# Another order for the first tiles, FFN taps in pairs (left, left, right, right), and a fourth FFN1 bank for the first 36 steps

### Which function is being tuned?

```python
xn = _layernorm(x)                          # 4 x 8192 tokens, D = 1024
# attention branch: GLU, a 15-tap filter over time (16 heads), projection
h = xn @ W1 + b1                            # D -> 2 D
a, g = split(h);  y = a * sigmoid(g)
conv = depthwise(y, softmax(conv_shared_weight))
attn = conv @ W2 + b2
# FFN branch: ternary weights, 8-bit rows, hidden size 4096
act_quant(x)    = clip(round(x * 127/max|x|), -128, 127) * max|x|/127   # per token
weight_quant(w) = clip(round(w / mean|w|), -1, 1) * mean|w|
h = act_quant(xn) @ weight_quant(w1).T
h = silu(depthwise 3 taps over time(h, conv_w) + conv_b)
ffn = act_quant(h) @ weight_quant(w2).T
out = x + attn + ffn
```

### What was edited?

In the first tiles: the order of the loads of x and W1 is another; the filter is computed, stored and read back earlier; the even pieces of W1's second set and all of W2 are cast by GpSimd instead of VectorE and ScalarE; ScalarE casts pieces 5 and 7 of the second set before it copies tile 3; the layer norm's small scratch has four slots instead of two, and `ln_b` of tile 3 stands before `ln_a` of tile 4. The background work on the FFN weights starts at tile 4 instead of 3, takes 5 or 6 units a tile instead of 5, and ends one tile earlier; the ternary units begin at tile 18 instead of 19, so that 4 instead of 8 are left for the second phase, and these stand at steps 7, 11, 15, 19 instead of 4 to 11. The first two windows of FFN1 are loaded during tiles 24 and 28 instead of after the last tile. In the second phase VectorE does the taps of two steps as left, left, right, right, and FFN1 rotates over four PSUM banks until step 36 and over three from there on (the fourth is then a bank of FFN2); the middle taps have four buffers.

```diff
+WIDE = 36
+def f1_slot(k):
+    return k % 4 if k < WIDE else k % 3
+def f1_free(k):
+    prev = [m for m in range(max(0, k - 7), k) if f1_slot(m) == f1_slot(k)]
+    return prev[-1] + 1 if prev else 0
...
-SUM_AT = 18
-QU_FROM = 19
+SUM_AT = 17
+QU_FROM = 18
...
 def mu_step(p):
-    return {3: 1, 4: 3}.get(p, 5)
+    return {4: 4, 15: 5}.get(p, 5 + p % 2)
...
+LEFT_AT = [7 + 4 * i for i in range(len(LEFT))]
...
-    lnc = sa("lnc", [128, 2 * 24])
+    lnc = sa("lnc", [128, 4 * 24])
-    tapA = sf("tapA", [128, 3 * WIN])
+    tapA = sf("tapA", [128, 4 * WIN])
-    f1bank = [bk[0], bk[1], bk[2]]
+    f1bank = [bk[0], bk[1], bk[2], bk[3]]
...
     def sp(e):
         sp_x(e, 0)
+        sp_x(e, 1)
         w1_load(e, 0, 0)
-        sp_x(e, 1)
-        w1_load(e, 0, 2)
-        w1_load(e, 0, 4)
         sp_x(e, 2)
-        w1_load(e, 0, 6)
+        for kc in range(2, KC, 2):
+            w1_load(e, 0, kc)
...
         e.dma_start(out=scr_n[0], in_=zrow).then_inc(d_z, 16)
-        sp_n(e, 0)
         e.wait_ge(v_f, 1)
...
         sp_x(e, 4)
-        sp_n(e, 1)
+        sp_n(e, 0)
         for kc in range(4):
             w2_load(e, kc)
+        sp_n(e, 1)
...
+            if p in (24, 28):
+                e.wait_ge(d_z, 16)
+                e.wait_ge(d_n[0], 16 * 3)
+                e.wait_ge(d_n[1], 16 * 3)
+                sp_win(e, (p - 24) // 4)
...
-        sp_win(e, 0)
-        sp_win(e, 1)
...
+    def pool_w1(e, kc):
+        e.wait_ge(d_w1[1][kc], 16)
+        e.tensor_copy(W1s[:, kc * E2:(kc + 1) * E2].rearrange("p (h c) -> p h c", h=2)[:, :, 512:1024],
+                      land[KC + kc].rearrange("p (h c) -> p h c", h=2)).then_inc(p_w1, 1)
+
+    def pool_w2(e, kc):
+        e.wait_ge(d_w2[kc], 16)
+        e.tensor_copy(W2s[:, kc * D:(kc + 1) * D], land[kc]).then_inc(p_w2, 1)
...
         pool_rstd(e, 2)
+        for kc in range(0, KC, 2):
+            pool_w1(e, kc)
...
         for p in range(3, NT):
             pool_rstd(e, p)
+            if p in (5, 6):
+                for kc in range(4 * (p - 5), 4 * (p - 4)):
+                    pool_w2(e, kc)
...
     def pe_f1(e, k):
-        bank = f1bank[k % 3]
+        bank = f1bank[f1_slot(k)]
-        if k >= 3:
-            e.wait_ge(v_Y, k - 2)
+        if f1_free(k):
+            e.wait_ge(v_Y, f1_free(k))
...
-            if is_conv(p):
+            if is_conv(p) and p != SUM_AT:
                 pe_conv(e, p, 0)
...
             pe_bias(e, p)
+            if p == SUM_AT:
+                e.wait_ge(v_qs, 1)
+                pe_conv(e, p, 0)
...
         act_sig(e, 2, 0)
+        act_w1(e, 1, (5, 7))
         act_xb(e, 3)
-        act_w1(e, 1, (5, 7))
...
-            if p == 3:
-                for kc in range(KC):
-                    e.wait_ge(d_w2[kc], 16)
-                    e.activation(W2s[:, kc * D:(kc + 1) * D], land[kc], Act.Copy).then_inc(a_w2, 1)
...
-            if 4 <= k < 4 + len(LEFT):
-                act_bg(e, "qu", LEFT[k - 4])
+            if k in LEFT_AT:
+                act_bg(e, "qu", LEFT[LEFT_AT.index(k)])
...
+    def dve_tap_left(e, k):
+        bank, c, A, Y = tap_bufs(k)
         e.wait_ge(a_A, k + 1)
+        e.scalar_tensor_tensor(A, bank[:, 0:WIN], cwc[:, c:c + 1], A, Alu.mult, Alu.add).then_inc(v_B, 1)
+
+    def dve_tap_right(e, k):
+        bank, c, A, Y = tap_bufs(k)
         e.wait_ge(v_B, k + 1)
         if k >= 8 and k % 4 == 0:
             e.wait_ge(a_h, k // 4 - 1)
+        e.scalar_tensor_tensor(Y, bank[:, 2:2 + WIN], cwc[:, c + 2:c + 3], A,
                                Alu.mult, Alu.add).then_inc(v_Y, 1)
...
+        dve_filter(e)
         dve_nT(e, 0)
...
-        dve_filter(e)
+        ln_a(e, 3)
         ln_c(e, 2)
-        dve_w1(e, 1, (0, 2))
         dve_nT(e, 2)
-        ln_a(e, 3)
+        ln_b(e, 3)
         dve_glu(e, 2, 0)
-        dve_w1(e, 1, (4, 6))
+        ln_c(e, 3)
         ln_a(e, 4)
-        ln_b(e, 3)
...
-            if k < STEPS:
-                dve_taps(e, k)
-            if 4 <= k < 4 + len(LEFT):
-                dve_clip(e, "qu", LEFT[k - 4])
+            if k < STEPS and k % 2 == 1:
+                dve_tap_left(e, k - 1)
+                dve_tap_left(e, k)
+                dve_tap_right(e, k - 1)
+                dve_tap_right(e, k)
+            if k in LEFT_AT:
+                dve_clip(e, "qu", LEFT[LEFT_AT.index(k)])
```

More of the change, by code:

```diff
@@ L90, in bg_units @@
 def bg_units(p):
-    if 3 <= p < SUM_AT - 1:
-        i = sum(mu_step(t) for t in range(3, p))
+    if 4 <= p < SUM_AT - 1:
+        i = sum(mu_step(t) for t in range(4, p))
         return [("mu", u) for u in range(i, min(NU, i + mu_step(p)))]
@@ L237, in build_nc @@
     a_w1 = sem("a_W1_cast")
-    a_w2 = sem("a_W2_cast")
     a_xb = sem("a_xn_bf16")
@@ L256, in build_nc @@
     v_w1 = sem("v_W1_cast")
+    p_w1 = sem("p_W1_cast")
+    p_w2 = sem("p_W2_cast")
     v_bn = sem("v_stats")
@@ L417, in pool_rstd @@
     def pool_rstd(e, p):
-        c = (p % 2) * 24
+        c = (p % 4) * 24
         v, y, t = lnc[:, c + 14:c + 15], lnc[:, c + 15:c + 16], lnc[:, c + 16:c + 17]
@@ L500, in w1_cast_wait @@
         if kc % 2 == 0:
-            e.wait_ge(v_w1, 4 * s + kc // 2 + 1)
+            e.wait_ge(p_w1 if s else v_w1, kc // 2 + 1)
         else:
@@ L580, in pe_w2 @@
             if t == 0:
-                e.wait_ge(a_w2, j + 1)
+                e.wait_ge(p_w2, j + 1)
             lhs = convT[:, j * WIN + (t % 2) * 128:j * WIN + (t % 2 + 1) * 128]
@@ L655, in pe @@
                 e.wait_ge(v_sp, 1)
-                e.wait_ge(a_cT, 4 * ((SUM_AT - 2) // 2))
+                e.wait_ge(a_cT, 4 * ((SUM_AT - 3) // 2))
                 for k3 in range(3):
@@ L728, in act_mu @@
         if n == 0:
-            e.wait_ge(v_w1, KC)
+            e.wait_ge(p_w1, KC // 2)
             e.wait_ge(a_w1, KC)
@@ L735, in act_mu @@
             if m == NU - KEPT + 1:
-                e.wait_ge(a_w2, KC)
+                e.wait_ge(p_w2, KC)
             if m < NU + 4:
@@ L792, in act_A @@
         hc = k % HC
-        bank = f1bank[k % 3]
+        bank = f1bank[f1_slot(k)]
         e.wait_ge(t_f1, k + 1)
-        if k >= 3:
-            e.wait_ge(v_Y, k - 2)
-        e.activation(tapA[:, (k % 3) * WIN:(k % 3 + 1) * WIN], bank[:, 1:1 + WIN], Act.Identity,
+        if k >= 4:
+            e.wait_ge(v_Y, k - 3)
+        e.activation(tapA[:, (k % 4) * WIN:(k % 4 + 1) * WIN], bank[:, 1:1 + WIN], Act.Identity,
                      bias=cbc[:, hc:hc + 1], scale=cwc[:, hc * 3 + 1:hc * 3 + 2]).then_inc(a_A, 1)
@@ L830, in act @@
             w1_load(e, 0, kc)
+        act_w1(e, 0, (1,))
         e.wait_ge(v_fs, 1)
@@ L833, in act @@
         act_xb(e, 0)
-        act_w1(e, 0, (1,))
+        act_w1(e, 0, (3,))
         act_xT(e, 0)
-        act_w1(e, 0, (3,))
+        act_w1(e, 0, (5,))
         act_xb(e, 1)
         act_xT(e, 1)
-        act_w1(e, 0, (5, 7))
+        act_w1(e, 0, (7,))
         act_sig(e, 0, 0)
@@ L905, in act @@
                 act_A(e, k)
-            if 4 <= k < 4 + len(LEFT):
-                act_bg(e, "qu", LEFT[k - 4])
-            if k == 4 + len(LEFT):
+            if k in LEFT_AT:
+                act_bg(e, "qu", LEFT[LEFT_AT.index(k)])
+            if k == LEFT_AT[-1] + 2:
                 act_bg_fin(e, NU - 1)
@@ L1072, in dve_scales, with tap_bufs @@
         e.nop().then_inc(v_qs, 1)
[L1074 to L1078, removed]
+    def tap_bufs(k):
+        return (f1bank[f1_slot(k)], (k % HC) * 3, tapA[:, (k % 4) * WIN:(k % 4 + 1) * WIN],
+                y4[:, (k % 8) * WIN:(k % 8 + 1) * WIN])
+    def dve_tap_left(e, k):
+        bank, c, A, Y = tap_bufs(k)
         e.wait_ge(a_A, k + 1)
-        e.scalar_tensor_tensor(A, bank[:, 0:WIN], cwc[:, hc * 3:hc * 3 + 1], A, Alu.mult, Alu.add).then_inc(v_B, 1)
+        e.scalar_tensor_tensor(A, bank[:, 0:WIN], cwc[:, c:c + 1], A, Alu.mult, Alu.add).then_inc(v_B, 1)
+    def dve_tap_right(e, k):
+        bank, c, A, Y = tap_bufs(k)
         e.wait_ge(v_B, k + 1)
@@ L1083, in dve_taps @@
             e.wait_ge(a_h, k // 4 - 1)
-        e.scalar_tensor_tensor(Y, bank[:, 2:2 + WIN], cwc[:, hc * 3 + 2:hc * 3 + 3], A,
+        e.scalar_tensor_tensor(Y, bank[:, 2:2 + WIN], cwc[:, c + 2:c + 3], A,
                                Alu.mult, Alu.add).then_inc(v_Y, 1)
@@ L1150, in dve @@
         ln_a(e, 0)
+        dve_b1_parts(e)
         ln_a(e, 1)
-        dve_b1_parts(e)
         dve_filter_shift(e)
+        ln_a(e, 2)
+        dve_w1(e, 0, (0,))
         ln_b(e, 0)
-        dve_w1(e, 0, (0,))
         ln_c(e, 0)
@@ L1158, in dve @@
         ln_b(e, 1)
-        ln_a(e, 2)
         dve_w1(e, 0, (4, 6))
+        dve_filter(e)
         dve_nT(e, 0)
@@ L1166, in dve @@
         dve_glu(e, 1, 0)
-        dve_filter(e)
+        ln_a(e, 3)
         ln_c(e, 2)
-        dve_w1(e, 1, (0, 2))
         dve_nT(e, 2)
-        ln_a(e, 3)
+        ln_b(e, 3)
         dve_glu(e, 2, 0)
-        dve_w1(e, 1, (4, 6))
+        ln_c(e, 3)
         ln_a(e, 4)
-        ln_b(e, 3)
         dve_glu(e, 0, 1)
-        ln_c(e, 3)
```

(6 more changed lines are left out.)

### Where does the old version spend its time?

How to read it: one execution, slowest core, us unless ns; L and a number is a source line. 1 busy time by engine, 2 the same in 40 slices (tenths; PEclk the granted TensorE clock), 3 DMA queues, 4 the chain that set the end, 5 groups by cost and what they waited for, 6 DMA issues and landing times.

```text
span 1482.5 us, 29884 instructions; the slowest of 8 cores (1477.5 to 1482.5 us)
## 1 busy us (share of the span) xinstructions
PE 1364.3 (92%) x9447; PEld 816.2 (55%) x9447; DVE 1123.9 (76%) x2029; ACT 869.6 (59%) x1256; POOL 437.3 (29%) x505
## 2 busy tenths in 40 slices
PE   3479999999999766999999999999999999999998
PEld 1134545444444444666666666666666666666653
DVE  4456676778885477788888888888888888888883
ACT  3266777478888585555555555555655555555540
POOL 4122122222220002333333433433333333324335
PEclk9789999999999989999999999999999999999999
DMA  9986899525764531221322223214213312322223
GB/s 280 180 270 224 301 310 304 183 100 176 256 238 163 147 98 16 53 63 44 72 83 48 59 72 73 59 45 100 59 44 88 73 44 61 80 63 59 55 74 86
DMA packets 121466, 177.94 MB, mean 120 GB/s; under 512 B 76452, under 2 KB 76624, under 8 KB 121312
## 3 DMA queue, kind: packets, MB, share of 16 engines
q1 hardware_dynamic: 98576, 97.13, 22.3%
q10 hardware_dynamic: 17792, 61.51, 13.1%
q0 software_dynamic: 4944, 17.39, 6.9%
HBM read 132.94 MB, written 43.07 MB: 119 GB/s over the span
## 4 chain that ended last, share of the span: by engine, by line
PE 58%; DVE 20%; issue 8%; ACT 7%; DMA 3%; DVEq 1%; ACTq 1%; SPq 1%; POOL 1%; POOLq 0%
PE bk L600 20%; PE bk L618 9%; PE bk L620 6%; PE bk L523 5%; PE bk L525 5%; DVE tapA L1080 5%; DVE mx L1099 4%; PE bT L620 3%; PE bk L583 3%; PE bk L584 3%; DVE ro L1147 2%; DVE y L1084 2%; ACT tapA L797 2%; DMA xr<-xin 2%; PE bC L565 2%
## 5 line engine op out<-in xcount | busy, mean ns | idle before, releaser
L600 PE MATMUL bk<-nTw,q 128*128 128x258 bf16 x4096 | 515.7, 276 | 34.3 <-DVE y L1084 26.6
L600 PEld LDWEIGHTS bk<-nTw,q 128*128 128x128 fp8e4 x4096 | 397.6, 98 | 155.3 <-issue 49.0
L797 ACT ACTIVATE tapA<-bk,cb_c,cw_c 128x256 f32<-128x256 f32 x512 | 282.4, 559 | 322.7 <-PE bk L600 300.8
L618 PE MATMUL bk<-q,n2T 128*128 128x512 fp8e4 x1024 | 387.6, 379 | 2.7 <-DVE n2T L1133 2.6
L1080 DVE SCALAR_TENSOR_TENSOR tapA<-bk,cw_c,tapA 128x256 f32<-128x256 f32 x512 | 245.3, 479 | 91.7 <-ACT tapA L797 87.8
L1084 DVE SCALAR_TENSOR_TENSOR y<-bk,cw_c,tapA 128x256 f32<-128x256 f32 x512 | 247.6, 484 | 63.1 <-DVE tapA L1080 22.5
L473 POOL TENSOR_TENSOR qt<-h2a,s2b 128x1024 f32<-128x1024 f32 x64 | 151.7, 2374 | 424.2 <-ACT s2b L918 217.1
L473 POOL TENSOR_TENSOR qt<-h2b,s2b 128x1024 f32<-128x1024 f32 x64 | 152.0, 2386 | 270.7 <-DVE n2T L1133 184.6
L523 PE MATMUL bk<-W1s,xnT 128*128 128x512 bf16 x512 | 197.6, 386 | 15.7 <-ACT W1s L822 13.3
L525 PE MATMUL bk<-W1s,xnT 128*128 128x512 bf16 x512 | 197.0, 385 | 0.0
L620 PE MATMUL bk<-q,n2T 128*128 128x512 fp8e4 x512 | 194.0, 379 | 0.0
(11 more groups left out here) (114 smaller groups left out, 1474.5 us busy)
## 6 DMA issues: line engine op xcount, KB each, us to landing
stg<-fw2t ACTq DMA_DIRECT2D x40, 512.0 KB, 6.7
xr<-xin SPq DMA_DIRECT2D x33, 512.0 KB, 9.3
scr_r<-rt SPq DMA_DIRECT2D x32, 512.0 KB, 4.7
ro<-scr_r SPq DMA_DIRECT2D x32, 512.0 KB, 3.5
ro<-xin POOLq DMA_DIRECT2D x32, 512.0 KB, 5.4
out<-ro SPq DMA_DIRECT2D x32, 512.0 KB, 2.9
q<-fw1t ACTq DMA_DIRECT2D x31, 512.0 KB, 9.7
q<-fw2t ACTq DMA_DIRECT2D x24, 512.0 KB, 10.0
```

The costliest lines, as they stand in the source:

```text
L600: i = e.matmul(bank[:, 0:258], q1[:, kc * HID + hc * 128:kc * HID + (hc + 1) * 128], nTw[:, o:o + 258], start=(kc == 0), stop=(kc == KC - 1))
L618: e.matmul(b0[:, 0:512], lhs, q2[:, hc * D:hc * D + 512], start=(hc == 0), stop=(hc == HC - 1))
L797: e.activation(tapA[:, (k % 3) * WIN:(k % 3 + 1) * WIN], bank[:, 1:1 + WIN], Act.Identity, bias=cbc[:, hc:hc + 1], scale=cwc[:, hc * 3 + 1 ...
```

### How long did it take before?

| | before |
|---|---|
| time, median of 3 runs | 1493.92 us (1491.35 to 1496.22) |
| profiled execution, its own time | 1484.11 us |
| its span (slowest core, core 4) | 1482.5 us |
| busy: TensorE, VectorE, ScalarE, GpSimd | 92%, 76%, 59%, 29% of the span |
| 0 to 100 us: TensorE busy | 48.8 us, granted clock 1.00 until 40 us, 0.74 to 0.83 from 40 to 100 us |
| 480 to 600 us: TensorE busy | 84.0 us |
| 520 to 600 us: VectorE, ScalarE busy | 59.3 us, 54.0 us |
| 900 to 1400 us: TensorE, VectorE busy | 494.2 us (3352 matmuls), 425.7 us |
| 0 to 100 us: DMA engines | 25.35 MB, mean 253 GB/s |

### Faster or slower?

New time over old: 0.9766, so faster.

| | before | after |
|---|---|---|
| time, median of 4 runs | 1494.39 us | 1459.72 us |
| ratio of after to before | | 0.9766, 95% interval 0.9744 to 0.9788 |
| profiled execution, its own time | 1484.11 us | 1458.0 us |
| its span | 1482.5 us (core 4) | 1456.4 us (core 5) |
| mean granted clock, median of cores 0 to 3; 4 to 7 | 0.978; 0.979 | 0.989; 0.984 |

The kernel became 2.34% faster, 34.7 us by the medians. In some executions of any version the cores of a die show a lower granted clock and take longer (here one of the four after the change, 1667.44 us); the ratios compare undisturbed executions alone.

The account below looks back on a forecast made before the run. The prediction took TensorE, busy 92% of the span, as the bound, with gains only where it idles: 13, 8 and 8 us, together minus 29 us, plus 10 us in the steady part, minus 19 us: 1475 us, range 1456 to 1496 us.

Parts of the forecast that it names:

- the early window loads: Passage into FFN1: loading windows earlier removes TensorE's 7.7 us wait; 8 us gained with the issues before it.
- the gain while FFN1 runs alone: Before FFN2: four banks, four fewer left-over units and no left-right gap give back 8 of 21.9 us right-tap waits.
- the start: First tiles: breaking the chain behind TensorE's 13.3 us wait for W1's second set and starting the filter earlier gain 13 us.
- the loss in the steady part: Steady part, 466 steps: paired taps free the bank later, costing 10 us, some 0.1 us per four steps.
- The strongest rival: Steady part: pairing costs 0.3 us per four steps, 35 us over 116 groups, ending at 1500 us; chance of slower 0.13.

### Why the forecast held, and which of its terms were off

The forecast was 1475 us in a range of 1456 to 1496 us; the measured 1459.72 us lies near its lower end. Its direction held. Of its four terms only the one for the early window loads was sound: the gain while FFN1 runs alone was sized at half, that of the start at three times what it was, and the loss in the steady part did not exist. That the range held owes something to luck: the start, taken too large, made up for a part of the two that were too low.

**The main cause of the outcome.** The kernel became faster by 34.7 us, and the largest part, 15.6 us on core 0, lies in the 46 steps in which FFN1 runs alone, before the first FFN2 matmul (94.7 to 79.1 us). It comes first from the left-over units, the pieces of work on ScalarE and VectorE that make the last FFN weights ternary; there were eight, one in each of the steps 4 to 11, and there are four, in the steps 7, 11, 15, 19. With eight of them put back in the steps 4 to 11, this stretch took 91.7 us instead of 79.0 us (medians of the cores): 12.7 us. With four in the steps 4 to 7 it took 85.7 us, so 6.7 us come from where the units stand, and 6.0 us from there being four fewer. Next comes the order of the taps: with left, right in each step again it took 6.8 us more, and with three PSUM banks for FFN1 instead of four 2.3 us more. The parts overlap. With taps and banks both put back the stretch took 86.2 us, 7.2 us more, which leaves 9.2 of the 16.4 us that the medians moved (95.4 to 79.0 us) to the rest of the change. So the units lead either way, with 9 to 13 us; a part of the 12.7 us arises only beside the paired taps.

**FFN1 alone, predicted 8 us, measured 16.** The prediction took the 21.9 us in which TensorE waited for right taps as what there was to win, and VectorE, busy 59.3 of 80 us, as the bound on it. This is the step that failed: on core 0 that wait fell by 1.5 us only, from 21.8 to 20.3 us, and it lay between 18 and 25 us in each of the runs that put back units, taps or banks, however long the stage was. What went was TensorE's busy time, from 66.3 to 57.4 us, with a granted clock of 0.98 instead of 0.88, and two other waits, 3.0 us of a W2 product for its bank and 2.1 us for the scale rows. In the kernel before, ScalarE was full while a unit stood in each step (10.00 of 10 us), and TensorE's clock fell to 0.58 for ten microseconds; with eight units put back it fell to 0.57, with the four spread out it stayed at 1.00 in these steps. A list of waits does not show that part. The prediction named the units in half a sentence and the banks first; it was the other way around.

**The steady part, predicted 10 us slower, measured 3.5 us faster** on core 0, 2.7 us by the medians. With single taps put back it took 887.0 us instead of 882.9 us. The argument was that in a pair a bank comes free later. That is true, and it costs 3.6 us of waits for right taps (5.5 to 9.1 us on core 0). The failed step was to leave out what the pair saves VectorE: an operation that waits for the one right before it started 0.58 us after it, one that doesn't 0.39 to 0.40 us. So two steps' taps take 1.57 us instead of 1.96 us of VectorE. Against the 3.6 us stand a wait of TensorE for the scale rows, 4.8 us in 13 pieces, that is gone, 0.9 us less for rounded rows, and 2.5 us less busy time of TensorE. That the freed time of VectorE ended the wait for the scale rows is the likely reading; that pairs ended it is shown. The page of the kernel before told a part of it:

```profile
L1084 DVE SCALAR_TENSOR_TENSOR y<-bk,cw_c,tapA 128x256 f32<-128x256 f32 x512 | 247.6, 484 | 63.1 <-DVE tapA L1080 22.5
```

VectorE's right taps had 63.1 us of idle before them, 22.5 of it put down to their left tap; the overlap of 0.08 us between neighbours (0.48 us long, 0.40 us apart) is in no idle number. The prediction named this gap for the first stage and did not carry it to the second.

**The start, predicted 13 us, measured 4.3 us.** The single wait of 13.3 us for pieces of W1's second set did vanish, and came back as 12.4 us when the old order of the first tiles was put back. But TensorE's other wait, for copies of tiles in BF16, grew from 24.5 to 36.4 us. The failed step was to subtract a wait without following what the freed engine would meet next. The filter's store, moved ahead, stood before a tile load whose issue took 12.88 us, and the change had put the store of tile 0's rows, which VectorE's buffer needs, behind both: VectorE waited 14.27 us for it. The start fell by 8.0 us between the two traces (104.7 to 96.7 us by the medians), and the run that puts the order back tells 4.3 of them. The rest may come from the background loads' later begin or from the other chip; no run was made on it. The prediction also called GpSimd's casts slower. Its W1 casts took 1.04 us each, ScalarE's 1.05 us, VectorE's 0.69 us, so they are slower than VectorE's alone. The Trainium skill, GPSIMD Engine Reference, section Engine selection, calls one-input operations on GpSimd roughly line-rate; here the cast took as long as ScalarE's and half as long again as VectorE's.

**The window loads, predicted 8 us, measured 6.0 us** (387.1 against 381.1 us for the tiles, with the late loads put back), and 1.7 us more while FFN1 runs alone. A wait of 5.3 us came back with them. This term was sound; 8 was read from a core where the wait was 7.7 us, on core 0 it was 5.5 us.

**The strongest rival**, that pairs cost 0.3 us in each of 116 groups of four steps and end it at 1500 us: the added waits for right taps are 3.6 / 116 = 0.03 us a group, and the steady part is shorter in sum.

**Do the parts add up?** Put back one at a time, they gave, by stage medians: units 12.7 - 1.9 = 10.8 us, pairs 6.8 + 4.1 = 10.9 us, bank 2.3 us, windows 6.0 + 1.7 = 7.7 us, first tiles 4.3 + 0.9 = 5.2 us, together 36.9 us beside the measured 34.7 us. That this is so near is chance in part: while FFN1 runs alone they sum to 23.5 us where 16.4 us moved, in the start and the tiles to 8.4 us where 15.7 us moved.

### What carries over to other kernels?

Where engines that alternate are near full, it matters in which steps leftover work stands, and its price is what the in-order neighbours lose meanwhile, not its own duration: here the same four units cost 6.7 us more in the consecutive steps 4 to 7 than in 7, 11, 15 and 19. Which of in a row, early, or before a step's own taps made that, no run separates. Interleave two independent chains on VectorE where one operation waits for the one just before it, and read such a cost from start to start, not from durations. The largest wait is not the gain to be had: here it stayed while the stage became 16 us shorter, so look at the granted clock and the busy time beside the waits. Before a wait is subtracted, look for the wait that is nearly as long behind it.

### What did the runs show of the hardware?

- A VectorE operation of 128x256 that waits for the one before it started 0.58 us after it (at times 0.65 us), an independent one 0.39 to 0.40 us, both 0.48 us long in the records.
- TensorE's granted clock fell to 0.57 in a stretch of 10 us that followed one in which it was busy 4.75 us (eight units in a row), and to 0.58 behind one with 5.21 us (the kernel before). In the same stage with three banks and spread units it stayed at 1.00, with 55.64 us busy of 81.20.
- The issue of a plain x load took 12.88 us in SyncE's queue behind the filter's store; the store, moved ahead by 12.7 us to right behind the issue of the W1 loads, landed after 30.3 us instead of 19.0 us.
- A cast of 128x1024 from FP32 to BF16 took 1.04 us on GpSimd, 1.05 us on ScalarE and 0.69 us on VectorE.
